# Reordering the tail of a LoRA MLP and ternary FFN kernel: three steps of the held-back FFN set beside the last chunk's down product

## The diff under test

Tail steps 0, 1 and 2 move ahead of the end of the last chunk: step 0 before the second row tile's down product, step 1 behind it, step 2 between the preceding FFN's two down products. These two now write `ps_t` and `ps_x` in place of `ps_u`. Tail step 0 uses the same two banks first; all later steps rotate through the other three pairs. The orders on ScalarE and VectorE follow: the first relu steps come ahead of the last chunk's `y_round`, the outputs of the preceding FFN come between the first tail blocks. At the end the turning of the last row tile by TensorE stands before the down product of the fifth, and the last two down products write `ps_o`.

```diff
--- before.py
+++ after.py
@@ -135,7 +135,7 @@
         yq = rbuf
         relu = rbuf
 
-        tail_relu_to = [gact[:, n].rearrange("p a n -> p (a n)") for n in range(2)] + [rbuf[:, 0]]
+        tail_relu_to = [gact[:, n].rearrange("p a n -> p (a n)") for n in (1, 0)] + [rbuf[:, 0]]
         q = sb("q", [P, TILES, H], BF16)
         qT = sb("qT", [P, TILES, KH, P], BF16)
         qT_kept = [sb(f"qT_kept{n}", [P, TILES, KH, P], BF16) for n in range(KEPT)]
@@ -399,8 +399,8 @@
         TAIL_ROWS = [(n, row) for n in (0, 1, None) for row in range(TILES)]
         TAIL_DOWN = {10: 0, 13: 1}
         TBANKS = 3
-        TAIL_DOWN_TO = [ps_t, ps_x, ps_t, ps_x, ps_g[0], ps_u[0]]
-        TAIL_BANK = [banks[3 if t == 1 else 1 if t == 2 else (0, 2, 1)[t % TBANKS]] for t in range(len(TAIL))]
+        TAIL_DOWN_TO = [ps_t, ps_x, ps_t, ps_x, ps_o[0], ps_o[1]]
+        TAIL_BANK = [banks[(t - 1) % TBANKS if t else 3] for t in range(len(TAIL))]
         CUT = 8 * P
         FFNS = NCH - 1 - KEPT
         FBASE = FSTEPS * FFNS
@@ -884,9 +884,21 @@
                                    start=(k == 0), stop=(k == KF - 1))
                 mm.then_inc(s_e, 1)
 
-            def ffn_down(i, s):
+            def ffn_down(i, s, to=ps_u):
                 pe.wait_ge(s_qhT[s], 16 * i)
-                down_rows(ps_u[s], qhT[:, s])
+                down_rows(to[s], qhT[:, s])
+
+            def tail_step(t):
+                kept, n = TAIL[t]
+                if t == 1:
+                    pe.wait_ge(s_tstd, NCH)
+                elif t == TBANKS:
+                    pe.wait_ge(s_yr, TILES * NCH)
+                elif t > TBANKS:
+                    pe.wait_ge(s_h, FBASE + t - TBANKS + 1)
+                if kept is None and n == 0:
+                    pe.wait_ge(s_qT, 16 * TILES * NCH)
+                ffn_block(n, TAIL_BANK[t], qT if kept is None else qT_kept[kept])
 
             def body(i, fresh=False, last=False):
                 beside = not isinstance(i, int) or i > KEPT
@@ -910,15 +922,24 @@
                 lora_a_down(i, ps_g[0], beside)
                 if beside:
                     taken(i, "f", FSTEPS - 1)
-                if not last:
+                if last:
+                    tail_step(0)
+                else:
                     lora_a(i + 1)
                 down(i, 1)
+                if last:
+                    tail_step(1)
                 if not last:
                     turn_t_gu(i + 1)
                 if fresh:
                     pe.wait_ge(s_w3, NP)
                 down_lora(i)
-                if beside:
+                if last:
+                    pe.wait_ge(s_h, FBASE + 1)
+                    ffn_down(i - KEPT, 0, banks[3])
+                    tail_step(2)
+                    ffn_down(i - KEPT, 1, banks[3])
+                elif beside:
                     ffn_down(i - KEPT, 0)
                     ffn_down(i - KEPT, 1)
                 else:
@@ -932,14 +953,6 @@
             with pe.Fori(2 + KEPT, LAST) as i:
                 body(i)
             body(LAST, last=True)
-
-            def tail_step(t):
-                kept, n = TAIL[t]
-                if t >= TBANKS:
-                    pe.wait_ge(s_h, FBASE + t - TBANKS + 1)
-                if kept is None and n == 0:
-                    pe.wait_ge(s_qT, 16 * TILES * NCH)
-                ffn_block(n, TAIL_BANK[t], qT if kept is None else qT_kept[kept])
 
             def tail_turn(banks_to):
                 pe.wait_ge(s_idb, 16)
@@ -954,26 +967,20 @@
             def tail_down(n):
                 kept, row = TAIL_ROWS[n]
                 pe.wait_ge(s_qhT_tail[n], 16 if n < TAIL_N - 1 else 2)
-                if n in (2, 3):
+                if n < 4:
                     pe.wait_ge(s_y, RBASE + n - 1)
-                elif n >= 4:
+                else:
                     pe.wait_ge(s_h, FBASE + len(TAIL) - NBLK + 1)
                 down_rows(TAIL_DOWN_TO[n], tail_qhT_of(kept)[:, row])
 
-            pe.wait_ge(s_y, RBASE - 1)
-            tail_step(0)
-            tail_step(1)
-            pe.wait_ge(s_y, RBASE)
-            tail_step(2)
-            tail_step(3)
-            pe.wait_ge(s_yr, TILES * NCH)
-            for t in range(4, len(TAIL)):
+            for t in range(TBANKS, len(TAIL)):
                 tail_step(t)
                 if t in TAIL_DOWN:
                     tail_down(TAIL_DOWN[t])
-            for n in range(2, TAIL_N - 1):
-                tail_down(n)
+            tail_down(2)
+            tail_down(3)
             tail_turn(banks[1])
+            tail_down(4)
             tail_down(5)
 
         @block.scalar
@@ -1206,8 +1213,10 @@
                 act.wait_ge(s_f, FBASE + t + 1)
                 if t == 0:
                     act.wait_ge(s_alo, PAIRS * NCH)
+                elif t == 1:
+                    act.wait_ge(s_tstd, NCH)
                 elif t == 2:
-                    act.wait_ge(s_q, TILES * NCH)
+                    act.wait_ge(s_q, TILES * LAST + 1)
                 elif t >= TBANKS:
                     act.wait_ge(s_h, FBASE + t - TBANKS + 1)
                 r = tail_relu_to[t % TBANKS][:, 0:c1 - c0]
@@ -1233,10 +1242,11 @@
                 nc.scalar.copy(to[:, 8:KF - 1].rearrange("p k n -> p (k n)"), src[1][:, 0:(KF - 9) * P])
                 nc.scalar.copy(to[0:FL, KF - 1], src[1][0:FL, (KF - 9) * P:(KF - 8) * P]).then_inc(done, 1)
 
+            tail_relu(0)
+            tail_relu(1)
             y_round(LAST, 0)
-            tail_relu(0)
             y_round(LAST, 1)
-            for t in range(1, len(TAIL)):
+            for t in range(2, len(TAIL)):
                 tail_relu(t)
                 if t % NBLK == 1 and t > NBLK:
                     tail_round(t // NBLK - 1)
@@ -1523,18 +1533,17 @@
                 h_scale(TILES * done + 1, FSTEPS * (done + 1), hbuf[:, 1], 1)
                 qh_store(TILES * done + 1, qh[:, 1], hbuf[:, 1], None if fresh else (s_qhT[1], 16 * done))
                 t_d_lanes(i)
-                if not last:
-                    t_gu_rows(i + 1, 0)
-                    t_gu_rows(i + 1, 1)
-                    tst_gu_copy(i + 1)
-                    d_scale(i, 0)
-                    d_scale(i, 1)
+                if last:
+                    return
+                t_gu_rows(i + 1, 0)
+                t_gu_rows(i + 1, 1)
+                tst_gu_copy(i + 1)
+                d_scale(i, 0)
+                d_scale(i, 1)
                 output(TILES * done, ps_u[0], 0, xres[:, 0], (s_xres, 16 * TILES * (done + 1)))
-                if not last:
-                    q_store(i, 0)
+                q_store(i, 0)
                 output(TILES * done + 1, ps_u[1], 1, xres[:, 1], (s_xres, 16 * TILES * (done + 1)))
-                if not last:
-                    q_store(i, 1)
+                q_store(i, 1)
 
             split_x(0)
             for n in range(8):
@@ -1602,14 +1611,16 @@
                 output(RBASE + n, TAIL_DOWN_TO[n], tail_column(kept, row), tail_xres_of(kept)[:, row],
                        (s_xres_kept, 16 * TILES * KEPT) if kept is not None else (s_xres, 16 * TILES * (FFNS + 1)))
 
+            tail_h(0)
             d_scale(LAST, 0)
             d_scale(LAST, 1)
+            tail_h(1)
+            output(RBASE - 2, ps_t, 0, xres[:, 0], (s_xres, 16 * TILES * FFNS))
             q_store(LAST, 0)
             tail_hunit()
-            tail_h(0)
+            tail_h(2)
+            output(RBASE - 1, ps_x, 1, xres[:, 1], (s_xres, 16 * TILES * FFNS))
             q_store(LAST, 1)
-            tail_h(1)
-            tail_h(2)
             tail_scale(0)
             for n in range(1, TAIL_N - 1):
                 for t in range(NBLK * n, NBLK * n + NBLK):
```

## The computation

```python
def cond(x):                                   # x is (128, 32, 512), one LoRA expert for each row of 32 tokens
    gate = lora_add(x @ W_gate.T, x, A_gate, B_gate)
    up = lora_add(x @ W_up.T, x, A_up, B_up)
    act = silu(gate) * up                      # 1376 wide
    return lora_add(act @ W_down.T, act, A_down, B_down)

def activation_quant(x):
    scale = 127.0 / clip(max(abs(x), axis=-1), EPS)
    return clip(round(x * scale), -128, 127) / scale

def bitlinear(x, w):
    return activation_quant(x) @ weight_quant(w).T     # ternary weights, 1376 x 512

def ffn(y):
    h = square(relu(bitlinear(y, w_gate))) * bitlinear(y, w_up)
    return bitlinear(h, w_down)

out = x + ffn(cond(x))
```

## Baseline

| | |
|---|---|
| median of 3 runs | 1040.61 us (1040.52 to 1041.62) |
| the profiled execution | 1041.82 us, span 1040.0 us, granted TensorE clock 0.995 |
| TensorE matmul (PE) | 1017.3 us busy, 98% of the span |
| TensorE weight load (PEld) | 713.3 us, 69% |
| VectorE (DVE) | 609.9 us, 59% |
| ScalarE (ACT) | 367.1 us, 35% |
| GpSimd (POOL) | 141.4 us, 14% |

### One profiled run, no edit

The page is one execution under the profiler, slowest core; times in us unless marked ns, Lnnn a source line. Parts: engine busy times, 40 slices in busy tenths (PEclk is TensorE's granted clock), DMA queues, the critical chain, the costliest instruction groups (busy, mean ns, idle before and its releaser), DMA issues.

```text
span 1040.0 us, 25437 instructions
## 1 busy us (share of the span) xinstructions
PE 1017.3 (98%) x9843; PEld 713.3 (69%) x9899; DVE 609.9 (59%) x1356; ACT 367.1 (35%) x486; POOL 141.4 (14%) x104
## 2 busy tenths in 40 slices
PE   9799999999999999999999999999999999999997
PEld 7667686758677585776858667586775857668443
DVE  6754558673736638375483745738366383753486
ACT  5416544532415133241421514224151332412274
POOL 1302021201101011110111102011010111101050
PEclk9899999999999999999999999999999999999999
DMA  9979769455444454543446434554444445430333
GB/s 311 320 266 248 234 180 255 132 147 159 125 103 142 112 134 129 136 146 93 110 129 159 134 87 118 138 155 129 107 147 107 123 129 144 147 90 21 77 73 102
DMA packets 139405, 150.81 MB, mean 145 GB/s; under 512 B 72641, under 2 KB 112322, under 8 KB 137442
## 3 DMA queue, kind: packets, MB, share of 16 engines
q1 hardware_dynamic: 126482, 126.27, 44.2%
q10 hardware_dynamic: 12880, 23.96, 7.2%
HBM read 86.31 MB, written 8.39 MB: 91 GB/s over the span
## 4 chain that ended last, share of the span: by engine, by line
PE 89%; DVE 3%; SPq 2%; issue 2%; DMA 2%; ACT 2%; POOL 0%; ACTq 0%; DVEq 0%
PE ps_o L637 11%; PE ps_o L638 10%; PE ps_o L639 10%; PE ps_u L883 6%; PE ps_g L637 5%; PE ps_g L638 5%; PE ps_g L639 5%; PE ps_u L638 5%; PE ps_u L637 5%; PE ps_u L639 5%; PE ps_u L724 5%; PE ps_g L722 4%; PE ps_g L866 2%; PE ps_o L724 1%; PE ps_g L686 1%
## 5 line engine op out<-in xcount | busy, mean ns | idle before, releaser
L1647 POOL TENSOR_TENSOR act_area<-gact,act_area 128x512 f16<-128x512 f32 x96 | 122.0, 1270 | 837.9 <-DVE act_area L1364 837.9
L1361 DVE SCALAR_TENSOR_TENSOR gact<-ps_u,gact 128x512 f32<-128x512 f32 x64 | 43.9, 685 | 184.2 <-ACT gact L1065 184.2
L637 PE MATMUL ps_g<-x_hi,wg_hi 128*128 128x256 f16 x500 | 136.8, 274 | 0.0
L638 PE MATMUL ps_g<-x_lo,wg_hi 128*128 128x256 f16 x500 | 136.7, 273 | 0.0
L639 PE MATMUL ps_g<-x_hi,wg_lo 128*128 128x256 f16 x500 | 136.7, 273 | 0.0
L637 PE MATMUL ps_u<-x_hi,wu_hi 128*128 128x256 f16 x500 | 136.3, 273 | 0.0
L638 PE MATMUL ps_u<-x_lo,wu_hi 128*128 128x256 f16 x500 | 136.3, 273 | 0.0
L639 PE MATMUL ps_u<-x_hi,wu_lo 128*128 128x256 f16 x500 | 136.3, 273 | 0.0
L637 PE MATMUL ps_o<-wd_both,act_area 128*128 128x512 f16 (+1 forms) x352 | 133.6, 380 | 0.0
L639 PE MATMUL ps_o<-wd_both,act_area 128*128 128x512 f16 (+1 forms) x352 | 133.4, 379 | 0.0
L638 PE MATMUL ps_o<-wd_both,act_area 128*128 128x512 f16 (+1 forms) x352 | 133.3, 379 | 0.0
(11 more groups left out here) (243 smaller groups left out, 2121.5 us busy)
## 6 DMA issues: line engine op xcount, KB each, us to landing
b_raw<-in_b_all SPq DMA_DIRECT2D x120, 204.0 KB, 3.9
b_gu<-b_hi SPq DMA_DIRECT2D x30, 688.0 KB, 5.3
qhT_area<-in_a_d_all SPq DMA_DIRECT2D x128, 88.0 KB, 2.1
b_gu<-b_lo SPq DMA_DIRECT2D x15, 688.0 KB, 8.0
x_stage<-in_xc SPq DMA_DIRECT2D x15, 512.0 KB, 3.6
xres<-in_x SPq DMA_DIRECT2D x28, 256.0 KB, 2.8
out<-xres SPq DMA_DIRECT2D x28, 256.0 KB, 2.3
x_stage<-in_a_gu_all SPq DMA_DIRECT2D x104, 64.0 KB, 2.5
```

Source lines behind the costliest of these rows:

```text
L637: pe.matmul(psum_out, l_hi, r_hi, start=first, stop=False)
L638: pe.matmul(psum_out, l_hi, r_lo, start=False, stop=False)
L1361: v.scalar_tensor_tensor(out=a, in0=banks[bank][1][0:M, 0:n * CH], scalar=gate_unscale * ACT_SCALE, in1=a, op0=ALU.mult, op1=ALU.mult).the ...
L1647: nc.gpsimd.tensor_tensor(act_lo[0:M, 2 * p:2 * p + n].rearrange("p a n -> p (a n)"), gact[0:M, p % 2, 0:n].rearrange("p a n -> p (a n)"), ...
```

## A guess before measuring

TensorE was taken as nearly always busy at a granted clock of 1.00, so only its waits could be given back. Gains of 0.35 us upstream and 1.75 from the turn sum to 2.1 us: 1038.5 us, range 1037.4 to 1039.8.

## Measured

New time over old: 0.9978, so close to no change.

| | before | after |
|---|---|---|
| median of 20 runs each, us | 1041.33 | 1038.94 |
| ratio of times, 95% interval | | 0.9978 (0.9968 to 0.9989) |
| profiled execution, us | 1041.82 | 1037.59 |
| span, us | 1040.0 | 1035.8 |
| PE busy, us | 1017.3 | 1014.2 |

A forecast was written before the change was run, and what follows sets the result against it.

The forecast's parts named there:

- The sum and its side: Whole kernel: 2.1 us less, 1038.5 us; chance 0.52 of faster by over 0.2%, 0.40 within, 0.08 slower.
- the three moved steps bring little: Tail steps ahead of or between the last down products: equal work changes places, two short gaps go, gain 0.35 us.
- the chain of rounding, GpSimd and DMA holds back the first tail down: First tail down: ScalarE rounds only behind the fifth step's relu, 0.3 us earlier; 1.53, 4.85 and 3.57 us follow.
- The size of that wait: TensorE's wait at the first tail down: grows to about 1.5 us from 1.2, taking up whatever TensorE gains before.
- the turn fills the wait for the fifth tile's transposed rows: Kernel's end: turning fits in the fifth down's 1.5 us wait, copies hide behind that down; gain 1.75 us.
- The way to the other side: Early tail blocks: VectorE's outputs and row stores delay later row tiles, chain 3 us later, about 1043 us; slower: 0.08.

## Looking back

### Why the prediction was right, and where a step of it missed

**The main cause.** The change gained 1.98 us in the trace (62.83 to 60.85 us from the last chunk's first LoRA product to the last output on VectorE), and 1.52 us of them come from one thing: TensorE turns the last row tile before the fifth tail down product instead of behind it. With that reordering alone this stretch went from 62.83 to 61.31 us. Before, TensorE did the fifth down, turned the last rows, and then stood for 1.37 us until ScalarE had copied the turned rows out of PSUM. TensorE's timeline in the kernel before:

```profile
1029.67 2.55 PE L883 MATMUL ps_g<-w_area,qhT_area 128*128 128x512 bf16 x11 [1.49 <-DMA qhT_area<-stage]
1032.05 0.61 PE L950 MATMUL ps_g<-b_raw,stage 128*128 128x128 bf16 x8
...
1034.20 2.55 PE L883 MATMUL ps_u<-w_area,qhT_area 128*128 128x512 bf16 x11 [1.37 <-ACT qhT_area L1234]
```

And in the changed kernel (the last row is the fifth and the sixth down together, with the record of one of the 22 matmuls missing):

```profile
1027.00 0.61 PE L963 MATMUL ps_g<-b_raw,stage 128*128 128x128 bf16 x8 [1.51 <-DVE stage L1606]
...
1027.61 4.92 PE L883 MATMUL ps_o<-w_area,qhT_area 128*128 128x512 bf16 x21
```

After, the fifth down's 2.4 us of matmuls lie over ScalarE's copies:

```profile
1027.64 1.01 ACT L1240 COPY qhT_area<-ps_g 128x1024 bf16<-128x1024 bf16 x1 [1.59 <-PE ps_g L963]
1028.55 0.38 ACT L1242 COPY qhT_area<-ps_u 128x256 bf16<-128x256 bf16 x1
1028.81 0.27 ACT L1243 COPY qhT_area<-ps_u 96x128 bf16<-96x128 bf16 x1
```

This is ScalarE's timeline in the changed kernel. The copies end at 1029.08, while TensorE's fifth and sixth downs run from 1027.61 without a wait; eleven matmuls took 2.38 us before (1029.67 to 1032.05), which puts the sixth's start near 1029.99, 0.9 us behind the copies.

**The sum and its side: right.** Forecast was 1038.5 us and 2.1 us less; measured were 1038.94 us, a ratio of 0.9978 (2.3 us less, 1.1 to 3.3), and 1.98 us in the trace. Two misses of opposite sign stand behind the nearness of 2.1 and 1.98: the moved steps brought 0.44 us instead of 0.35, the turn 1.52 instead of 1.75. The absolute time was counted from a median of 3 runs (1040.61 us); from the median of 20 (1041.33 us) the same 2.1 us would have given 1039.2. Whether the gain is over 0.2%, which was given a chance of 0.52, is not settled: the interval of the ratio (0.9968 to 0.9989) reaches to both sides of 0.998.

**That the three moved steps bring little: right, 0.35 us forecast, 0.44 measured.** With the turn put back to its old place and all else of the change kept, the stretch was 62.39 us and the time could not be told from that of the kernel before (ratio 0.9999). The reasoning was that steps of equal work change places on a busy engine, so that only short gaps go. They can be read, ahead of the fourth and of the fifth step. Before, TensorE waited ahead of the fourth for VectorE to read the first step's block, whose banks it reuses, as the chain of the kernel before shows:

```profile
992.18 0.70 DVE wg_hi L1568
992.88 0.05 issue
992.93 0.39 PE ps_g L722
...
994.83 0.38 PE ps_o L722
```

The fourth step starts only when VectorE has multiplied the first block, and the fifth starts 1.90 us behind the fourth. The fifth does not reuse the second step's banks, but the program lets it wait for the second block all the same. VectorE was through with that at 994.68, and TensorE loaded the fifth step's first weights at 994.80:

```profile
993.99 0.69 DVE L1568 TENSOR_TENSOR wg_hi<-ps_x,gact 128x512 f32<-128x512 f32 x1
994.80 0.10 PEld L722 LDWEIGHTS ps_o<-w_area,qT_kept 128*128 128x128 bf16 x1 [0.47 <-issue]
```

That this is what made the second gap is not shown, since the profile names no releaser there. In the changed kernel the first blocks are long read, and TensorE's timeline has these starts for the two steps:

```profile
990.41 0.38 PE L722 MATMUL ps_o<-w_area,qT_kept 128*128 128x512 bf16 x1
...
992.14 0.38 PE L722 MATMUL ps_g<-w_area,qT_kept 128*128 128x512 bf16 x1
```

Now they are 1.73 us apart, eight matmuls of 0.216 us at a granted clock of 1.00, the upper of its two levels. The Trainium skill, TensorE: Matmul & The Clock Gate, section "Wait — 56ns, not 53.3ns?", has 215.7 ns from start to start for 512 columns at 2.4 GHz; the trace agrees. The gap ahead of the fourth step gave 0.27 us (18.97 us from the LoRA product before, 18.70 after), the one ahead of the fifth 0.17 us.

**That the chain of rounding, GpSimd and DMA holds back the first tail down: right, and shown.** The forecast said that whatever TensorE gains earlier would be waited away there, since ScalarE rounds the first row tile only behind the fifth step, and 1.53 us of rounding, 4.85 us on GpSimd and 3.56 us of DMA follow. VectorE started the maximum over that row tile 20.59 us from the LoRA product instead of 22.47, 1.9 us earlier, and the round still started only 0.44 us earlier (23.52 instead of 23.96). With the round put one step forward in the changed kernel, it started at 21.79 us, TensorE's 1.2 us wait for the first tile's transposed rows went, and the stretch fell from 60.85 to 60.00 us. That step forward needs the moved steps: the scale that the round multiplies by was ready at 23.4 us before and at 21.5 us in the changed kernel. So the moved steps had made room of 1.9 us on VectorE, and the order on ScalarE left most of it unused.

**The size of that wait: wrong in a detail.** TensorE's wait for the first tile's transposed rows was forecast to grow from 1.2 to 1.5 us and stayed at 1.2. TensorE did not come earlier than before relative to the chain, because it first waited 0.6 us at the tenth step for VectorE's seventh block; VectorE does that block behind the sixth step's, and the sixth step's relu stands behind the same rounding on ScalarE. Before there were two short waits in its place:

```profile
PE ps_g L722 <- DVE wu_hi L1568: 0.2, 1, 0.2
PE ps_g L722 <- DVE wg_hi L1568: 0.2, 1, 0.2
```

Counted from start to start, the matmuls lose 0.77 us there in both kernels, so TensorE was ready for the first tail down 0.45 us earlier, just as the chain was. The sum was not touched, as TensorE can't start before the DMA has landed, however early it comes.

**The step that missed: that the turn fills the wait for the fifth tile's transposed rows.** It was forecast that TensorE would turn within the 1.5 us for which it had waited for the DMA, so that the fifth down starts at an unchanged time and the turn brings 1.75 us. The turn needs VectorE's store of the last rows, which ends just when the DMA lands: by the chain the store's part ended at 1026.85, and the DMA, issued at 1023.41, took 3.5 us. So TensorE waits as long as before (1.5 us, now for the store), and then turns, which takes 0.61 us where the forecast's sum had 0.3 (from 1029.43 to 1029.7); the kernel before has the same 0.6 in the rows above, from 1032.05 on. The fifth down starts 0.19 us later than before (55.90 us from the LoRA product instead of 55.71), although all else had come 0.45 us forward. What pays is only the copies' latency: from the end of that wait to the last down it was 4.53 us (1029.67 to 1034.20) and is now 2.99 (1027.00 to about 1029.99). That is 1.54 us instead of 1.75; the turn alone measured 1.52.

**The way to the other side did not occur.** The strongest rival was that VectorE's outputs of the preceding FFN and its row stores, now between the early blocks, delay the second and third row tile, so that rounding and GpSimd start 3 us later. Counted from the LoRA product, VectorE started the maximum of the second tile at 27.06 us instead of 27.50, and of the third at 31.76 instead of 32.53. It idled 0.78 us and 0.29 us between those blocks in the changed kernel, waiting for ScalarE's squares.

### What to carry to other kernels

When a product needs TensorE's turn and another engine's copies, put independent matmuls between the turn and the product: what is gained is the time of the copies (TensorE's wait was 1.4 us here, the gain 1.5), and not the wait in front of the turn unless the turn's input is early too. Moving steps of equal work on an engine that is busy all the time gains only the gaps at the old places; follow the next join with a slow chain (here round, GpSimd, DMA, 10 us) and ask what starts it, since moving its first instruction (here one step forward on ScalarE) gained a further 0.85 us where moving three steps of TensorE had gained 0.44; the first made use of the room that the second had left. Where an effect of 2 us stands against runs that scatter by several, measure it in the trace between two events around the change.

### What the runs showed of the hardware

GpSimd took 4.84 us for the store that VectorE does in 0.87 us, the same subtract and minimum from f32 to bf16 over 1376 columns: 3.5 ns a column against 0.63. The rows are from the timelines of GpSimd and VectorE in the changed kernel:

```profile
1006.90 4.84 POOL L1673 TENSOR_SCALAR wu_lo<-wu_hi 128x1376 bf16<-128x1376 f32 x1 [0.31 <-ACT wu_hi L1232]
...
1015.49 0.87 DVE L1606 TENSOR_SCALAR wu_lo<-wu_hi 128x1376 bf16<-128x1376 f32 x1
```

The Trainium skill, GPSIMD Engine Reference, section 4.1 "Engine selection", calls GpSimd about 2x slower for operations with two inputs and "roughly line-rate" with one. This operation has one input and is 5.6 times slower (4.84 / 0.87); the measurement decides.

The same work took different times before the change acts. The LoRA product of the last chunk's down began at 973.96 us in the kernel before and at 971.71, 975.35, 974.97 and 973.99 us in the profiles of the changed kernel, of the turn alone, of the moved steps alone and of the changed kernel with the first round one step earlier. The windows view gives the granted clock of the first two stretches of 50 us (window, length, busy us and instructions of each engine, granted clock, DMA share, GB/s); the kernel before, then the changed one:

```profile
0.00:50.00 50.00, 42.52 (x428) 35.99 (x429) 35.53 (x52) 25.59 (x31) 11.64 (x11) 0.94 0.99 319
50.00:100.00 50.00, 47.77 (x510) 35.29 (x509) 27.36 (x57) 18.32 (x28) 9.34 (x5) 0.96 0.84 246
```

```profile
0.00:50.00 50.00, 42.48 (x436) 35.88 (x437) 37.24 (x53) 25.31 (x31) 12.94 (x11) 0.98 0.97 314
50.00:100.00 50.00, 47.77 (x525) 35.72 (x524) 27.09 (x58) 19.79 (x32) 8.61 (x6) 0.99 0.88 265
```

From 100 us on the clock is 1.00 in both. The profile that granted least in the first 100 us (0.95 and 0.94, with the turn alone) was the latest at the LoRA product, and the one that granted most (0.98 and 0.99, the changed kernel) the earliest. Between the ends the order does not follow the clock: the profiles of the moved steps alone and of the earlier round had the same 0.97 and 0.97 and began 0.98 us apart, and the later of them (974.97 us, the moved steps alone) began behind the kernel before with its 0.94 and 0.96. So the clock of that phase is at most a part of the scatter, and the cause was not tried.
